# Recurrence kernel: two convolutions moved to the chunk's tail tap by tap, state updates in pairs

## The chip, the cores and the metric

The kernel runs on one core of a Trainium2 chip. The metric is the device time of one launch in microseconds (us). The profiled execution is one further launch, recorded by the hardware profiler. The engines of the core are named TensorE (PE), VectorE (DVE), ScalarE (ACT), GpSimd (POOL) and SyncE (SP); each has a queue that it works off strictly in the order written.

## The reference, cut to what matters

A pre-norm residual block: a gated linear recurrence over 512 steps for 8 batch rows, and behind it two layers of local attention and a feed-forward part. The change touches the recurrence alone:

```python
q = silu(conv4(x @ Wq.T)); k = silu(conv4(x @ Wk.T)) * DK**-0.5; v = silu(conv4(x @ Wv.T))
a = sigmoid(x @ Wa.T + ba); beta = sigmoid(x @ Wb.T + bb)
for t in range(512):                       # S: [b, 8 heads, 64, 128]
    err = k_t . S - v_t
    S = a_t * S - beta_t * outer(k_t, err)
    o_t = q_t . S
```

conv4 is a causal depthwise convolution of four taps. All values are fp32.

## The kernel before, in words

`recurrence` works through the 512 steps in 16 windows of 32 steps; a window has two chunks of 16 steps (`at.m` 0 and 1, the first and the second half of a window), a chunk four sub-blocks of 4 steps. While a chunk is computed, a part of the next window's projections, convolutions and decays is prepared beside it: in first halves q and k (tiles q0 to q3, k0 to k3), in second halves v (v0 to v7). Each engine has its order written out by hand: `pe_chunk`, `act_chunk`, `pool_chunk`, `dve_chunk`. Engines wait for each other by semaphores, whose counts are worked out by `at.n(per, k)` (per chunk) and `at.w(per, k)` (per window).

In a chunk DVE solves sub-block j (`dve_sub`) and writes its part of W; PE turns W (`pe_turn_w`), ACT copies it to `w_rows` (`act_w`), PE multiplies it with `cross` (`pe_cross`), and DVE's next sub-block starts from that product (`x_done`). The turn of W for j = 1 to 3 also waits for POOL's decay of the older part of W (`pool_decay_w`, `w_decayed`). Between the sub-blocks DVE does convolutions: the last tap comes from ACT with the bias (`act_project`), the other three are three operations on DVE (`dve_conv`), two for tiles that read PSUM ("conv" tiles) and for "raw" tiles (q0, q1, v2, v5) from a copy in SBUF that ACT makes. `CONV_GROUPS` says which tiles are done in which of a chunk's four places: behind the sub-blocks 0, 1 and 2, and the fourth in the tail. ACT applies silu to a group in `act_silu`.

The tail carries the state over to the next chunk. The state S lies in eight banks (f = 0 to 7). PE spreads the decays into the banks (`pe_spread`: banks 0, 1, 4, then 2, 3, then 5, 6, 7), DVE multiplies each with S (`dve_fade`), PE adds the outer products (`pe_update`: banks 0 to 3, then 4 to 7), ACT (banks 0 to 5) and DVE (6, 7) copy them back to SBUF (`act_state`, `dve_state`), PE reads the first and the second half of the state (`pe_state_read`), ACT and DVE copy the results (`act_read`, `dve_read`), PE turns them (`pe_turn_read`), and DVE's `dve_start` of the next chunk follows.

POOL's queue in a second half ends with `pool_coef(nxt, 0)`, `pool_beta_v` in two halves, `pool_cross(nxt)`, `pool_coef(nxt, 1)` and `pool_ends(nxt)`. The first half of `pool_beta_v` waits for the silu of the first 13 convolutions (`V_HALF`), the second for that of all 16 (`V_DONE`); the sixteenth is v5. `dve_sub` of sub-block 0 waits for `end_ready`, which `pool_ends` gives, before it writes W. POOL's `pool_decays` in second halves waits for ACT's last projection of the window (`proj_used`).

`pe_fill` is one matmul without use for the result, just ahead of the turn of W3.

## Time and profile before

| | |
|---|---|
| median of 3 runs | 3962.04 us (3956.72 to 3973.21) |
| profiled execution, own time | 3958.9 us |
| its span in the profile | 3957.1 us |
| PE busy over the span | 3240.5 us (82%) |
| DVE busy | 2484.5 us (63%) |
| ACT busy | 1802.6 us (46%) |
| POOL busy | 1747.0 us (44%) |
| mean granted PE clock | 0.934 |

The span is the time between the first and the last instruction of the profiled execution; some 2 us lie around it. Busy shares are means over stages that differ: the recurrence fills 1516.8 us from 125.8 us on. "PEclk" is the clock granted to PE, 1.00 for 2.4 GHz and 0.50 for 1.2 GHz. The stretches of the first group of rows are the whole recurrence, a first half, the second half behind it, and one of the three longest second halves. In rows of a timeline, "[1.04 <-DVE r_W L951]" says that the engine stood idle for 1.04 us before this row, and what ended it.

### The profile page before, as it was taken

The numbers are of one execution on the slowest core, as the hardware profiler recorded it, in microseconds if no ns is written. First come the engines' busy times: TensorE is split into PE (matmuls) and PEld (weight loads), VectorE is DVE, ScalarE is ACT, GpSimd is POOL, SyncE is SP. The second block draws the span as 40 slices with busy tenths as digits, with TensorE's granted clock in tenths as the row PEclk, the third lists the DMA queues.
The fourth block names the chain that finished last, engine by engine and source line by source line (L and its number), as shares of the span: only waits on it lengthen the run. The fifth ranks groups of instructions, "written<-read, shape, count | busy, mean of one in ns | idle before, by whom it ended". The sixth has DMA issues, their size and how long they took to land. (4 is left out here: it accounts for less than half of the span.)

```text
span 3957.1 us, 70268 instructions
## 1 busy us (share of the span) xinstructions
PE 3240.5 (82%) x25496; PEld 2162.4 (55%) x25496; DVE 2484.5 (63%) x4659; ACT 1802.6 (46%) x3924; POOL 1747.0 (44%) x1911
## 2 busy tenths in 40 slices
PE   4788888888888888699977978889877877788787
PEld 2566666666666666588845354444534435344353
DVE  4788888888888888665565363645527455274552
ACT  3665656666565555444544242433414334143341
POOL 1677777777677677422233140413305133051330
PEclk8999999999899899799989989899988989889988
DMA  5011111111111111233230000000020000000000
GB/s 170 20 31 31 31 31 31 31 46 44 29 34 31 31 31 31 76 106 101 95 101 1 19 4 6 17 1 12 1 76 16 1 33 1 22 12 1 22 1 16
DMA packets 127466, 137.80 MB, mean 35 GB/s; under 512 B 76928, under 2 KB 106768, under 8 KB 120592
## 3 DMA queue, kind: packets, MB, share of 16 engines
q1 hardware_dynamic: 127120, 133.29, 11.1%
q8 instruction: 204, 3.34, 0.4%
q14 instruction: 142, 1.16, 0.1%
HBM read 92.10 MB, written 41.17 MB: 34 GB/s over the span
## 5 line engine op out<-in xcount | busy, mean ns | idle before, releaser
L1580 PE MATMUL f_mm<-f_wqkv,f_X 128*128 128x512 f32 x768 | 364.3, 620 | 97.0 <-ACT f_qk_all L1799 49.8
L1683 PE MATMUL f_mm<-f_cen,f_w 128*128 128x512 f32 x768 | 349.6, 615 | 32.8 <-ACT f_cen L1864 21.6
L1948 POOL TENSOR_TENSOR f_PR<-f_PR,f_rinv 128x1024 f32<-128x1024 f32 (+1 forms) x128 | 214.9, 1679 | 306.4 <-DVE f_rinv L2034 305.2
L903 DVE SCALAR_TENSOR_TENSOR r_conv<-r_p,r_cw,r_conv 128x256 f32<-128x256 f32 x612 | 286.0, 481 | 36.2 <-ACT r_conv L646 21.6
L1924 POOL TENSOR_TENSOR f_qk_all<-f_qk_all,f_sqr_rot 128x1024 f32<-128x1024 f32 x64 | 150.2, 2348 | 338.7 <-DVE f_sqr_rot L1990 338.7
L1580 PEld LDWEIGHTS f_mm<-f_wqkv,f_X 128*128 128x128 f32 x768 | 142.8, 197 | 285.4 <-issue 186.0
L1841 ACT ACTIVATE f_PR<-f_sim,f_nmax 128x256 f32<-128x256 f32 (+1 forms) x512 | 221.7, 445 | 143.4 <-DVE f_nmax L2016 125.7
L1683 PEld LDWEIGHTS f_mm<-f_cen,f_w 128*128 128x128 f32 x768 | 149.9, 197 | 235.5 <-issue 198.4
L1939 POOL TENSOR_TENSOR f_X<-f_x_next,f_X 128x1024 f32<-128x1024 f32 x16 | 30.3, 1895 | 541.6 <-SPq L1741 309.6
L787 POOL TENSOR_TENSOR r_prod<-r_KQ,r_K 128x192 f32<-128x192 f32 (+2 forms) x390 | 198.5, 542 | 106.1 <-PE r_g L516 100.7
L2089 DVE SCALAR_TENSOR_TENSOR f_hid<-f_mm,f_b,f_gel 128x512 f32<-128x512 f32 x96 | 72.1, 751 | 270.4 <-PE f_mm L1683 240.6
L2016 DVE TENSOR_REDUCE f_nmax<-f_sim 128x4 f32<-128x1024 f32 (+1 forms) x128 | 139.6, 1091 | 162.2 <-PE f_sim L1610 151.5
L475 PE MATMUL r_x<-r_cross,r_w_rows 128*128 128x64 f32 x1536 | 189.0, 276 | 37.3 <-ACT r_w_rows L675 37.3
L1897 ACT ACTIVATE f_gel<-f_mm,f_b 128x512 f32<-128x512 f32 x96 | 66.0, 687 | 329.4 <-PE f_mm L1683 329.3
L475 PEld LDWEIGHTS r_x<-r_cross,r_w_rows 128*128 128x128 f32 x1536 | 178.7, 191 | 57.1 <-issue 57.1
L1426 POOL TENSOR_TENSOR g_og<-g_z,g_sg 128x512 f32<-128x512 f32 x64 | 81.3, 1271 | 275.0 <-ACT g_sg L1237 275.0
L947 DVE TENSOR_TENSOR r_tmp<-r_coef,r_x 128x384 f32<-128x384 f32 (+2 forms) x384 | 192.9, 502 | 13.2
L675 ACT ACTIVATE r_w_rows<-r_t 128x512 f32<-128x512 f32 x256 | 138.5, 595 | 109.3 <-PE r_t L459 108.2
L646 ACT ACTIVATE r_conv<-r_p,r_cb,r_cw 128x256 f32<-128x256 f32 x272 | 145.9, 561 | 88.1 <-PE r_p L434 87.0
L1690 PE MATMUL f_mm<-f_hid,f_w 128*128 128x512 f32 x384 | 168.6, 595 | 17.5 <-DVE f_hid L2089 17.5
L948 DVE TENSOR_TENSOR r_x<-r_x,r_tmp 128x384 f32<-128x384 f32 (+2 forms) x384 | 170.6, 444 | 13.2
L1605 PE MATMUL f_sim<-f_KT,f_QT 64*128 64x256 f32 (+1 forms) x1024 | 150.9, 420 | 31.0 <-ACTq L1844 31.0
(232 smaller groups left out, 8523.2 us busy)
## 6 DMA issues: line engine op xcount, KB each, us to landing
g_o_in<-o_d SPq DMA_DIRECT2D x18, 1024.0 KB, 6.0
r_bt<-beta_d SPq DMA_DIRECT2D x17, 1024.0 KB, 6.9
o_d<-r_V SPq DMA_DIRECT2D x16, 1024.0 KB, 4.6
r_btk<-betak_d SPq DMA_DIRECT2D x34, 256.0 KB, 5.1
r_xn_w<-xn_d SPq DMA_DIRECT2D x18, 256.0 KB, 6.1
g_xn_in<-xn_d SPq DMA_DIRECT2D x18, 256.0 KB, 2.7
x_d<-g_x SPq DMA_DIRECT2D x17, 256.0 KB, 4.2
xf_d<-g_xf SPq DMA_DIRECT2D x17, 256.0 KB, 2.0
```

The costliest lines, as they stand in the source:

```text
L475: mm = pe.matmul(flat(j % 2).rearrange("p (k h n) -> p h k n", k=2, h=2)[:, :, :, g * 16:(g + 1) * 16], w_rows[:, g, :], cross[:, j - 1, : ...
L787: ins = pool.tensor_tensor(pr[:, :, :, PAIR[i]], KQ[:, par, :, at.m, :, j * ST + i + 1:(j + 1) * ST].rearrange("p c k t -> p k c t"), Kw[: ...
L903: ins = dve.scalar_tensor_tensor(out=conv[:, s, :, :], in0=src[:, :, tap:tap + WT], scalar=c_w[:, cc, tap:tap + 1], in1=conv[:, s, :, :], ...
L947: own.run(dve.tensor_tensor(tmp[:, :, :, 0:n], c, w, ALU.mult))
L948: own.run(dve.tensor_tensor(x[:, :, :, i + 1:], x[:, :, :, i + 1:], tmp[:, :, :, 0:n], ALU.add))
L1580: m = pe.matmul(b.ps[:, :], X[:, u, k, off:off + P], w_qkv[:, k, kind * INNER:(kind + 1) * INNER], start=(k == 0), stop=(k == KC - 1))
L1605: pe.matmul(b.ps[:, hh, i, lo:], QT[rows, u, hp, t * P:(t + 1) * P], KT[rows, u, hp, (t - 1) * P + lo:(t + 1) * P], start=(i == 0), stop=F ...
L1683: m = pe.matmul(b.ps[:, :], w_1[:, k, col:col + P], cen[:, u, k, :], start=(k == 0), stop=(k == KC - 1))
L1690: m = pe.matmul(b.ps[:, :], w_2[:, i, m_ * P:(m_ + 1) * P], hid[:, i, :], start=(i == 0), stop=(i == HIDT - 1))
L1841: nc.scalar.activation(PR[:, k % 4, h4, lo:], b.ps[:, hh, i, lo:], ACT.Exp, bias=nmax[:, k % 2, h4:h4 + 1], accum_out=rsum[:, k % 2, h4:h4 ...
L1924: own.order(pool.tensor_tensor(r, r, rot.rearrange("p (h d) -> p h d", d=D), ALU.add), s["rot_used"], n(it, TT, i + 1))
L1948: pool.tensor_tensor(pr, pr, ri, ALU.mult).then_inc(s["scaled"], 1)
```

## The change

The grouping of convolutions changes: q0 and v5, raw tiles, go from behind sub-block 2 to the tail. In the tail DVE does the convolutions tap by tap (`dve_tap`): in both halves of a window the first tap of the first tile lies between the fades of banks 4 and 5, and the two others behind the fade of bank 7. In first halves two taps of the second tile (q1) lie between the copies of the state and the copy of the read, and its last tap behind that. PE updates banks 0 and 1, then spreads banks 5, 6, 7, then updates banks 2 and 3; `upd_done` counts three instead of two per chunk, and ACT's copies of banks 0 and 1 wait for the first update alone. ACT does two of the three projections of slot 1 (or 4) ahead of the block diagonal. ACT's silu of the tail group in second halves (v5) comes behind its copies of banks 4 and 5. POOL's queue stays as it is.

```diff
@@ -250,8 +250,8 @@
     TILES = [tile for slot in SLOT for tile in slot]
     SLOT_AT = [sum(len(slot) for slot in SLOT[:n]) for n in range(len(SLOT) + 1)]
 
-    CONV_GROUPS = ((("k", 0), ("k", 1)), (("k", 2), ("k", 3)), (("q", 2), ("q", 3), ("q", 0)), (("q", 1),),
-                   (("v", 0), ("v", 1)), (("v", 3), ("v", 4), ("v", 2)), (("v", 6), ("v", 7), ("v", 5)), ())
+    CONV_GROUPS = ((("k", 0), ("k", 1)), (("k", 2), ("k", 3)), (("q", 2), ("q", 3)), (("q", 0), ("q", 1)),
+                   (("v", 0), ("v", 1)), (("v", 3), ("v", 4), ("v", 2)), (("v", 6), ("v", 7)), (("v", 5),))
     CONVS = [key for group in CONV_GROUPS for key in group]
     NT, NCONV, NRAW = len(TILES), len(CONVS), 4
     TILE_OF = [next(i for i, tile in enumerate(TILES) if tile[:2] == key) for key in CONVS]
@@ -411,7 +411,7 @@
 
             @block.tensor
             def _(pe):
-                init((pe, proj_done, NT), (pe, gq_done, 4), (pe, turned_w, 8), (pe, x_done, 3), (pe, upd_done, 2),
+                init((pe, proj_done, NT), (pe, gq_done, 4), (pe, turned_w, 8), (pe, x_done, 3), (pe, upd_done, 3),
                      (pe, xs_done, 2),  (pe, spread_done, 3), (pe, gram_done, 1), (pe, kt_done, 2))
 
         def pe_project(pe, at, slot):
@@ -602,10 +602,11 @@
             pe_spread(pe, at, (2, 3))
             pe_fill(pe, at, 1)
             pe_turn_w(pe, at, 3)
-            pe_update(pe, at, (0, 1, 2, 3))
+            pe_update(pe, at, (0, 1))
             pe.wait_ge(w_copied, at.n(8, 8))
             pe.wait_ge(o_copied, at.n(4, 4))
             pe_spread(pe, at, (5, 6, 7))
+            pe_update(pe, at, (2, 3))
             pe_state_read(pe, at, 0)
             pe_update(pe, at, (4, 5, 6, 7))
             pe_state_read(pe, at, 1)
@@ -620,9 +621,9 @@
         def conv_slot(i):
             return 4 + RAW_TILES.index(i) % 3 if i in RAW_TILES else CONV_OF[i] % 4
 
-        def act_project(act, at, slot):
+        def act_project(act, at, slot, lo=0, hi=None):
             par = at.par
-            for i in range(SLOT_AT[slot], SLOT_AT[slot + 1]):
+            for i in range(SLOT_AT[slot], SLOT_AT[slot + 1])[lo:hi]:
                 kind, n, mode, bank = TILES[i]
                 act.wait_ge(proj_done, at.w(NT, i + 1))
                 ps = P_PS[bank]
@@ -689,7 +690,7 @@
 
         def act_state(act, at, f):
             r, b4 = divmod(f, 4)
-            act.wait_ge(upd_done, at.n(2, 1 + f // 4))
+            act.wait_ge(upd_done, at.n(3, (1, 1, 2, 2, 3, 3)[f]))
             s = S[:, 16 * r:16 * r + 16, :].rearrange("p (g b) v -> p g b v", b=4)[:, :, b4, :]
             nc.scalar.activation(s, S_PS[f].rearrange("p (g v) -> p g v", g=4), ACT.Copy).then_inc(s_act, 1)
 
@@ -708,7 +709,7 @@
         def act_k_rows(act, at, first=False):
             nxt = at.next()
             if not first:
-                act.wait_ge(upd_done, at.n(2, 2, back=1))
+                act.wait_ge(upd_done, at.n(3, 3, back=1))
             for half in range(2):
                 act.wait_ge(kt_done, nxt.n(2, half + 1))
                 nc.scalar.activation(k_rows[:, nxt.cp, 4 * half:4 * half + 4, :],
@@ -744,8 +745,9 @@
             act_w(act, at, 0)
             act_out(act, at, 0)
             act_coef(act, at, 2)
+            act_project(act, nwin, slot + 1, 0, 2)
             act_block_diag(act, own, at)
-            act_project(act, nwin, slot + 1)
+            act_project(act, nwin, slot + 1, 2)
             act_coef(act, at, 3)
             act_w(act, at, 1)
             act_out(act, at, 1)
@@ -764,11 +766,11 @@
             act_out(act, at, 3)
             for f in range(4):
                 act_state(act, at, f)
-            if at.m == 1:
-                act_silu(act, nwin, group + 3)
             act_read(act, at, 0)
             for f in (4, 5):
                 act_state(act, at, f)
+            if at.m == 1:
+                act_silu(act, nwin, group + 3)
             act_read(act, at, 1)
             if at.m == 0:
                 act_silu(act, nwin, group + 3)
@@ -888,22 +890,25 @@
             own.settle()
 
 
-        def dve_conv(dve, own, at, group, lo=0, hi=None):
-            cis = range(GROUP_AT[group], GROUP_AT[group + 1])
-            for ci in cis[lo:hi]:
-                i = TILE_OF[ci]
-                s, cc = conv_slot(i), conv_column(i)
-                if TILES[i][2] == RAW:
-                    dve.wait_ge(raw_ready, at.w(NRAW, RAW_TILES.index(i) + 1))
-                    src = raw[:, s - 4, :, :]
-                else:
-                    src = P_PS[TILES[i][3]][:, 0:B * (TH - 1)].rearrange("p (b t) -> p b t", b=B)
-                dve.wait_ge(proj_used, at.w(NT, i + 1))
+        def dve_tap(dve, own, at, group, n, tap):
+            ci = GROUP_AT[group] + n
+            i = TILE_OF[ci]
+            s, cc = conv_slot(i), conv_column(i)
+            if TILES[i][2] == RAW:
+                dve.wait_ge(raw_ready, at.w(NRAW, RAW_TILES.index(i) + 1))
+                src = raw[:, s - 4, :, :]
+            else:
+                src = P_PS[TILES[i][3]][:, 0:B * (TH - 1)].rearrange("p (b t) -> p b t", b=B)
+            dve.wait_ge(proj_used, at.w(NT, i + 1))
+            ins = dve.scalar_tensor_tensor(out=conv[:, s, :, :], in0=src[:, :, tap:tap + WT],
+                                           scalar=c_w[:, cc, tap:tap + 1], in1=conv[:, s, :, :],
+                                           op0=ALU.mult, op1=ALU.add)
+            own.run(ins) if tap else ins.then_inc(conv_done, 1)
+
+        def dve_conv(dve, own, at, group):
+            for n in range(len(CONV_GROUPS[group])):
                 for tap in (2, 1, 0):
-                    ins = dve.scalar_tensor_tensor(out=conv[:, s, :, :], in0=src[:, :, tap:tap + WT],
-                                                   scalar=c_w[:, cc, tap:tap + 1], in1=conv[:, s, :, :],
-                                                   op0=ALU.mult, op1=ALU.add)
-                    own.run(ins) if tap else ins.then_inc(conv_done, 1)
+                    dve_tap(dve, own, at, group, n, tap)
 
         def dve_scale_read(dve, at, r, hh, lo, hi, out):
             ps = XS_PS[r][hh].rearrange("p (c k t) -> p k c t", c=16, k=2)[:, :, :, lo:hi]
@@ -962,7 +967,7 @@
 
         def dve_state(dve, at, f):
             r, b4 = divmod(f, 4)
-            dve.wait_ge(upd_done, at.n(2, 2))
+            dve.wait_ge(upd_done, at.n(3, 3))
             s = S[:, 16 * r:16 * r + 16, :].rearrange("p (g b) v -> p g b v", b=4)[:, :, b4, :]
             dve.tensor_copy(s, S_PS[f].rearrange("p (g v) -> p g v", g=4)).then_inc(s_dve, 1)
 
@@ -984,15 +989,22 @@
             dve_sub(dve, own, at, 2)
             dve_conv(dve, own, nwin, group + 2)
             dve_sub(dve, own, at, 3)
+            last = group + 3
             for f in range(5):
                 dve_fade(dve, at, f)
-            dve_conv(dve, own, nwin, group + 3, 0, 1)
+            dve_tap(dve, own, nwin, last, 0, 2)
             for f in range(5, 8):
                 dve_fade(dve, at, f)
-            dve_conv(dve, own, nwin, group + 3, 1)
+            dve_tap(dve, own, nwin, last, 0, 1)
+            dve_tap(dve, own, nwin, last, 0, 0)
             for f in (6, 7):
                 dve_state(dve, at, f)
+            if at.m == 0:
+                dve_tap(dve, own, nwin, last, 1, 2)
+                dve_tap(dve, own, nwin, last, 1, 1)
             dve_read(dve, at)
+            if at.m == 0:
+                dve_tap(dve, own, nwin, last, 1, 0)
             own.settle()
```

## Rows read from the trace of the kernel before

**Rows 1.** By stretch: length; busy us of PE, PEld, DVE, ACT, POOL; PEclk; DMA

```profile
125.81:1642.60 1516.79, 1273.40 (x15836) 990.09 (x15835) 1268.01 (x2496) 905.00 (x1791) 1109.17 (x1531) 0.97 0.11 31
...
407.78:453.87 46.09, 38.46 (x497) 29.74 (x496) 39.39 (x78) 28.07 (x57) 33.12 (x46) 1.00 0.23 64
453.87:500.71 46.84, 38.48 (x497) 29.74 (x496) 39.80 (x78) 28.49 (x57) 35.73 (x49) 1.00 0.01 2
...
1019.16:1070.05 50.89, 43.35 (x498) 34.06 (x497) 39.80 (x79) 28.93 (x57) 35.75 (x49) 0.87 0.01 2
```

**Rows 2.** Timeline (start us, duration, engine, line, operation), DVE, first half

```profile
426.66 0.62 DVE L939 TENSOR_TENSOR r_x<-r_x,r_dec 128x384 f32<-128x384 f32 x1 [1.68 <-PE r_x L475]
...
434.31 2.61 DVE L903 SCALAR_TENSOR_TENSOR r_conv<-r_raw,r_cw,r_conv 128x256 f32<-128x256 f32 x3
...
441.21 0.42 DVE L951 TENSOR_TENSOR r_W<-r_x,r_end 128x256 f32<-128x256 f32 x1
```

**Rows 3.** Timeline, PE and its weight load, the same first half

```profile
421.10 1.21 PE L434 MATMUL r_p<-r_xn_w,r_wk 128*128 128x280 f32 x4 [1.01 <-ACT r_conv L646]
...
433.16 1.97 PE L475 MATMUL r_x<-r_cross,r_w_rows 128*128 128x64 f32 x16 [0.34 <-ACT r_w_rows L675]
...
436.98 0.30 PEld L524 LDWEIGHTS r_p<-r_dec_t,r_pick 32*128 32x128 f32 x4 [0.23 <-DVE r_conv L903]
...
439.52 1.12 PE L572 MATMUL r_t<-r_wq,r_id 128*128 128x512 f32 x2
441.69 1.09 PE L459 MATMUL r_t<-r_id,r_W 128*128 128x128 f32 x8 [1.04 <-DVE r_W L951]
```

**Rows 4.** Timeline, POOL, the same first half

```profile
438.66 1.59 POOL L813 TENSOR_TENSOR r_W<-r_W,r_dec 128x768 f32<-128x768 f32 x1
```

**Rows 5.** Timelines of DVE and of PE, the second half that follows

```profile
480.76 3.02 DVE L903 SCALAR_TENSOR_TENSOR r_conv<-r_raw,r_cw,r_conv 128x256 f32<-128x256 f32 x3
...
479.55 1.97 PE L475 MATMUL r_x<-r_cross,r_w_rows 128*128 128x64 f32 x16 [0.34 <-ACT r_w_rows L675]
...
488.53 1.09 PE L459 MATMUL r_t<-r_id,r_W 128*128 128x128 f32 x8 [1.03 <-DVE r_W L951]
```

**Rows 6.** Timeline, POOL, the same second half

```profile
477.06 0.67 POOL L820 TENSOR_TENSOR r_a<-r_A 128x256 f32<-128x256 f32 x1 [0.92 <-ACT r_conv L646]
...
486.33 1.60 POOL L813 TENSOR_TENSOR r_W<-r_W,r_dec 128x768 f32<-128x768 f32 x1
...
489.12 4.97 POOL L861 TENSOR_TENSOR r_V<-r_V,r_bt 128x512 f32<-128x512 f32 x4
494.02 3.49 POOL L843 TENSOR_TENSOR r_cross<-r_gram,r_rmask 128x256 f32<-128x256 f32 x6
...
499.91 0.91 POOL L834 TENSOR_TENSOR r_end<-r_a,r_A 128x256 f32<-128x256 f32 x1
```

**Rows 7.** Timelines of ACT and of PE, tail of the first half

```profile
442.38 0.60 ACT L675 ACTIVATE r_w_rows<-r_t 128x512 f32<-128x512 f32 x1 [3.33 <-PE r_t L459]
...
444.08 0.38 PE L565 MATMUL r_p<-r_w_rows,r_k_rows 32*128 32x128 f32 x2 [1.30 <-DVE r_g L961]
...
445.08 0.28 PE L524 MATMUL r_t<-r_dec_t,r_pick 32*128 32x128 f32 x2
...
447.53 0.22 PE L498 MATMUL r_p<-r_KQ,r_bd_k 128*32 128x32 f32 x2 [1.38 <-ACT r_S L694]
```

**Rows 8.** Timelines of ACT, end of the second half, and DVE, next chunk's W0

```profile
497.35 0.59 ACT L694 ACTIVATE r_S<-r_t 128x512 f32<-128x512 f32 x1
...
505.64 0.42 DVE L951 TENSOR_TENSOR r_W<-r_x,r_end 128x256 f32<-128x256 f32 x1
```

**Rows 9.** DVE's read copy (timeline), and all raw taps (min/median/max ns)

```profile
452.81 0.69 DVE L973 COPY r_prod<-r_p 128x512 f32<-128x512 f32 x1 [1.51 <-PE r_p L505]
...
L903 DVE SCALAR_TENSOR_TENSOR r_conv<-r_raw,r_cw,r_conv x204: 476/794/1254, 85.5 to 1621.6; 128x256 f32<-128x256 f32 x102
```

**Rows 10.** Timeline, DVE, the first chunk

```profile
132.43 0.43 DVE L951 TENSOR_TENSOR r_W<-r_x,r_end 128x256 f32<-128x256 f32 x1 [1.73 <-POOL r_end L834]
```

## The prediction

> **What bounds the kernel now.** I read the page first: the span is 3957.1 us, and the change touches the recurrence alone, 1516.8 us of it in 32 chunks [rows 1]. Then the stretches, one per chunk: an undisturbed window of two chunks takes 46.09 + 46.84 = 92.93 us at the full granted clock (1.00 is the 2.4 GHz level) [rows 1]. 16 of them would be 1486.9 us; the other 29.9 us go with chunks in which the granted clock fell to 1.2 GHz for a while, as the one of 50.89 us at a mean of 0.87 [rows 1]. Then the timelines of each engine. In a chunk the four sub-blocks are one chain: VectorE (DVE) solves a sub-block and writes W, TensorE (PE) turns it, ScalarE (ACT) copies, PE multiplies, DVE goes on. The convolutions stand between the sub-blocks on DVE and cost something only where they end after PE's product.
>
> **1. The raw convolution leaves sub-block 3's way (q0, v5).** First half of a window: its taps run at 434.31 for 2.61 us, so that sub-block 3 starts at 436.9 [rows 2], but PE's product had ended at 433.16 + 1.97 = 435.1 [rows 3]. The start gains 1.8 us. What comes next is the turn of W3, at 441.69 [rows 3], which needs three things. DVE's W3 would be at 441.63 - 1.8 = 439.8 [rows 2]. POOL's decay of W ends at 438.66 + 1.59 = 440.25 [rows 4]. PE's own queue ahead of the turn ends with the fill at 439.52 + 1.12 = 440.64, 0.23 us of which its weight load waited for the same convolution, so 440.4 [rows 3]. PE is now last, at 440.4: gain 1.3 us of the 1.8. Second half: the taps end at 480.76 + 3.02 = 483.8, the product had ended at 479.55 + 1.97 = 481.5 [rows 5]: 2.3 us. But POOL's decay ends at 486.33 + 1.60 = 487.93 [rows 6], the turn was at 488.53 [rows 5]: only 0.6 us are left.
>
> **2. ACT evacuates two projections before the block diagonal.** PE waits 1.01 us for ACT before the third projection of the slot, at 421.10 [rows 3], since ACT copies the block diagonal first. With that gone PE turns W1 about 0.9 us earlier. In the first half DVE idles 1.68 us for the product that follows [rows 2], so that the chunk gains 0.95 us (between 0.56, where ACT's copies of coefficients become last, and 1.1), and PE's and POOL's queues move with it. In the second half DVE has three convolutions there and gains nothing; but POOL's decays, which waited 0.92 us for ACT's last projection [rows 6], start about 0.6 us earlier, and POOL was last at the turn: 0.6 us. So the turn of W3 comes 1.3 + 0.95 = 2.25 us earlier in the first half, 0.6 + 0.6 = 1.2 us in the second.
>
> **3. Updates in pairs.** Before, the update of all four starts 2.39 us after the turn (444.08 - 441.69), behind the fourth fade, and the first read at 5.84 us (447.53) [rows 7]. Now the pair needs the first half of ACT's w_rows, at 442.38 + 0.60 - 441.69 = 1.29 us [rows 7], and fades that are done by then. How long half an update takes the trace doesn't show. An update of four row groups takes 445.08 - 444.08 = 1.0 us and the spread of three about the same per step [rows 7], so two groups cost between 0.5 and 1.0; I take 1.0, since fewer groups didn't shorten the spread. Then: 1.3, pair 1.0, spread 0.9, pair 1.0 and 0.15 to its end, ACT's two copies 1.1 (0.49 apart, 0.60 the last [rows 8]): 5.45 us against 5.84. Gain 0.4 us per chunk; with 0.5 us per pair it would be 1.4. The copies of the first two banks are hidden beside spread and second pair. The fades of banks 5 to 7 wait for the spread, which ends 1 us earlier; between them stand one or two raw taps, on DVE's idle time. The second update isn't due before 6.7 us, the fades end at about 5.3.
>
> **4. q1 tap by tap around the last read copy (first half only).** Two raw taps go into the gap of 1.51 us before DVE's copy of the read [rows 9]. A raw tap took 476 ns at least, 794 in the middle, 1254 at most [rows 9]: two are 1.0 to 1.6 us, hidden or nearly. The third stands between that copy and the next chunk's first operation, which waits for PE's turn of the read anyway: the tap's 0.48 to 0.8 us run beside that turn. I charge 0.1 us per window; wholly uncovered it would be 0.8.
> The Trainium skill (SBUF — State Buffer, "SBUF: two separate sides") says that DVE with two SBUF inputs and GpSimd lock each other out for a whole instruction. A tap that starts behind one of POOL's operations of 0.91 us [rows 6] would take 1.4 us, and three of them would cost some 1.5 us a window; the middle of 204 taps, 794 ns, speaks for less.
>
> **5. The wait that comes in.** v5's convolution is the sixteenth, and POOL's second half of beta times V waits for its silu. Behind it in POOL's queue stand cross, the coefficients and the ends. Now beta runs at 489.12, right behind the coefficients, and the ends are done at 499.91 + 0.91 = 500.82 [rows 6]; W0 of the next chunk, which needs them, is written at 505.64 [rows 8]: a cushion of 4.8 us. In the changed kernel v5's silu stands behind ACT's copies of banks 4 and 5, which end at 497.35 + 0.59 = 497.94, that is 9.4 us after the turn at 488.53 [rows 5, 8]; less 0.4 (step 3), plus 0.42 for the silu: 9.45. Then POOL: half of 4.97 us for beta, and 500.82 - 494.02 = 6.8 us from cross to ends [rows 6], 9.3 us in all: ready 18.75 us after the turn. W0 could be written at 505.64 - 488.53 = 17.1, less 0.4, so 16.7. DVE waits 2.0 us, once per window, with its whole chain behind it; 1.7 to 2.6 if POOL runs slower beside DVE. Such a wait is in the trace once: 1.73 us for r_end in the first chunk [rows 10].
>
> **Sum.** Per window 2.25 + 1.2 + 0.8 - 0.1 - 2.0 = 2.15 us, by 16: 34 us. The low clock costs 29.9 us now. Where it fell in the tail PE had idled before and after a turn; steps 1 and 3 fill most of that idle time, the wait of step 5 opens another. I take 6 us back, with ends of 25 us back and 35 us more. 40 us off the profiled execution's 3958.9 us give 3919; its time is 3 us under the median of 3962.0, so 3922.
>
> **Rivals.**
> A. POOL's wait eats the gain. It breaks even at a wait of 4.15 us instead of 2.0. That would be if beta, cross and ends were slowed by half beside DVE's copies, or the taps of v5 delayed the silu. For it: nine operations in a row, all behind one wait. Against: POOL's operations in the trace hardly differ between stretches (cross 3.49 us here). With a partial form, also that of locked taps in step 4, the time is 3942 to 3965.
> B. Slower: the clock. At 1.2 GHz a step of an update takes 0.21 us instead of 0.11, and there are now three bursts in a row before the first read. If every second half lost what the longest of them lost, 50.89 - 46.84 = 4.05 us [rows 1], and every first half the half of it, 6.1 us a window, that would be 97 us against 30 now: 3962 - 34 + 67 = 3995. It decides from a loss of 4 us a window on.
> C. The low clock all but vanishes, since PE has no idle time around the turn: 34 + 25 us off, 3903.
>
> **Chances.** Forecast 0.5, C 0.18, A 0.19, B 0.13. The range goes from 3885 (C with cheap half updates) to 3966 (A's end). 0.5% is about what can be told from no change, 20 us here: faster 0.68, same 0.18, slower 0.14.
>
> **What would show it.** Sub-block 3 starts right behind PE's product; the turn of W3 has no idle time of PE before it in first halves and follows POOL's decay in second ones; the first update starts 1.3 us after the turn; DVE shows 16 waits for POOL's r_end of about 2 us before W0. Wrong would be: waits for r_end over 4 us, a first read later than 5.84 us after the turn at full clock, or a mean granted clock of the recurrence under 0.97 [rows 1].

## The result, and the profile after

The changed kernel takes 3916.41 us (median of 4 runs, 3914.14 to 3919.91), the kernel before 3959.38 us (3951.55 to 3973.21, 4 runs): a ratio of 0.9886, with a 95% interval of 0.9864 to 0.9909. 3922 us had been forecast. The profiled execution took 3919.91 us with a span of 3918.1; the mean granted clock was 0.939 (before 0.934).

Stretches of the changed kernel, columns as in [rows 1]: the whole recurrence; a first half, the second half behind it, the next first half; and a piece of the last one's tail.

```profile
49.65:1608.32 1558.67, 1321.59 (x16164) 1022.01 (x16164) 1266.51 (x2552) 943.34 (x1853) 1137.49 (x1561) 0.97 0.12 35
496.07:541.82 45.75, 39.46 (x497) 30.51 (x496) 39.57 (x79) 27.89 (x55) 39.90 (x58) 1.00 0.23 65
541.82:587.31 45.49, 39.40 (x497) 30.65 (x497) 38.74 (x79) 29.16 (x58) 29.05 (x38) 1.00 0.01 2
587.31:634.17 46.86, 40.76 (x497) 31.59 (x496) 38.69 (x79) 27.91 (x55) 39.71 (x58) 0.96 0.22 63
...
627.10:630.50 3.40, 3.14 (x80) 2.46 (x63) 0.91 (x2) 1.28 (x3) 3.40 (x6) 0.50 0.02 5
```

The first line counts from the first instruction of the recurrence, its filling included, so it isn't the 1516.8 us of [rows 1]. For comparison I take the time from the start of the first chunk to that of the thirty-second (the first operation of `dve_start` in each): 1466.8 us before, 1426.9 after, 39.9 less. The rest of the profiled executions lies outside: 3.4 us more ahead of the first chunk, 2.5 us less behind the start of the thirty-second, so that the spans differ by 39.0 us; the medians differ by 43. At full clock a window now takes 45.75 + 45.49 = 91.24 us against 92.93 [rows 1], 1.69 less; over 15 windows, that is 25 us. The first chunk, which has no silu of v5 to wait for and has lost its own wait [rows 10], is 3 us shorter (47.20 and 44.05). The other 11 us come from the clock. Low clock is now found in 12 of the 16 first halves, always as in the last two lines: some 3.4 us at 1.2 GHz late in the tail, 1.1 to 1.3 us each, 14 us together; before, 26 us went that way. Ahead of the first chunk the span lost 3.4 us (it starts at 129.2 us, before at 125.8). That start lay between 124.1 and 129.4 us in the traces of these kernels, with longer or shorter stretches of low clock in the filling; I count it as no part of the change. The lost wait of the first chunk belongs to it: where the first chunk started at 125.5 to 125.9 us (e6, e13 and e14 below), the wait for r_end was 1.75 to 1.80 us, and where it started at 127.5 us or later there was none. So some 1.5 us of the first chunk's 3 are not the change's either.

DVE, W of sub-block 0 in that first half (timeline), and then, from the view of that source line, how long DVE waited there in all (us, times).

```profile
502.98 0.43 DVE L956 TENSOR_TENSOR r_W<-r_x,r_end 128x256 f32<-128x256 f32 x1 [2.01 <-POOL r_end L836]
...
  POOL r_end L836: 30.0, 15
```

What POOL did ahead of it, and ACT's silu of v5 (timelines of POOL and of ACT, tail of the second half before).

```profile
485.24 2.69 POOL L863 TENSOR_TENSOR r_V<-r_V,r_bt 128x512 f32<-128x512 f32 x2
493.67 2.51 POOL L863 TENSOR_TENSOR r_V<-r_V,r_bt 128x512 f32<-128x512 f32 x2 [5.74 <-ACT r_V L671]
496.14 3.47 POOL L845 TENSOR_TENSOR r_cross<-r_gram,r_rmask 128x256 f32<-128x256 f32 x6
...
502.00 0.88 POOL L836 TENSOR_TENSOR r_end<-r_a,r_A 128x256 f32<-128x256 f32 x1
...
493.17 0.42 ACT L671 ACTIVATE r_V<-r_conv 128x256 f32<-128x256 f32 x1
```

POOL stands for 5.74 us in front of the second half of beta times V, until v5's silu, and then works through beta, cross, coefficients and ends without a gap until 502.88; DVE goes on 0.1 us later. It is the wait of step 5, in each window whose predecessor prepares it.

PE around the turn of W3 (timeline, updates and reads; the spreads between are left out): first half, then second half.

```profile
528.72 1.13 PE L572 MATMUL r_t<-r_wq,r_id 128*128 128x512 f32 x2
529.68 1.04 PE L459 MATMUL r_t<-r_id,r_W 128*128 128x128 f32 x8
531.06 1.05 PE L565 MATMUL r_p<-r_w_rows,r_k_rows 32*128 32x128 f32 x14 [0.34 <-DVE r_g L966]
...
532.89 1.06 PE L565 MATMUL r_g<-r_w_rows,r_k_rows 32*128 32x128 f32 x16
535.23 0.22 PE L498 MATMUL r_p<-r_KQ,r_bd_k 128*32 128x32 f32 x2 [1.28 <-ACT r_S L695]
...
575.40 1.06 PE L459 MATMUL r_t<-r_id,r_W 128*128 128x128 f32 x8 [0.57 <-issue]
576.81 1.05 PE L565 MATMUL r_p<-r_w_rows,r_k_rows 32*128 32x128 f32 x14 [0.34 <-ACT r_w_rows L676]
...
580.97 0.22 PE L498 MATMUL r_p<-r_KQ,r_bd_k 128*32 128x32 f32 x2 [1.28 <-ACT r_S L695]
```

In the first half the turn follows PE's own fill without idle time, 33.61 us into the chunk (before 441.69 - 407.78 = 33.91). In the second half it stands at 33.58 (before 34.66), behind POOL's decay, which ended at 573.70 + 1.60 = 575.30 (timeline of POOL). The first update starts 1.38 and 1.41 us after the turn, the first read 5.55 and 5.57. From the turn to the next chunk it takes 12.14 us in the first half and 11.91 in the second; both were 12.18 [rows 1, 3, 5].

DVE in the second half and in the tail of the first (timeline).

```profile
573.79 0.42 DVE L956 TENSOR_TENSOR r_W<-r_x,r_end 128x256 f32<-128x256 f32 x1
574.13 1.28 DVE L966 TENSOR_TENSOR r_p<-r_S,r_p 128x512 f32<-128x512 f32 x2
575.33 1.29 DVE L966 TENSOR_TENSOR r_g<-r_S,r_g 128x512 f32<-128x512 f32 x2
...
532.15 1.22 DVE L903 SCALAR_TENSOR_TENSOR r_conv<-r_raw,r_cw,r_conv 128x256 f32<-128x256 f32 x1
...
538.91 1.87 DVE L903 SCALAR_TENSOR_TENSOR r_conv<-r_raw,r_cw,r_conv 128x256 f32<-128x256 f32 x2
540.81 0.69 DVE L978 COPY r_prod<-r_p 128x512 f32<-128x512 f32 x1
541.42 0.47 DVE L903 SCALAR_TENSOR_TENSOR r_conv<-r_raw,r_cw,r_conv 128x256 f32<-128x256 f32 x1
```

DVE's W3 is ready at 574.21, 1.2 us before the turn at 575.40, and the four fades of banks 0 to 3 end at 576.62, ahead of ACT's rows. Before, W3 was written right before the turn, in first halves at 441.63 for 441.69 [rows 2, 3]. In the read copy's row the idle time of 1.51 us [rows 9] is gone: the two taps fill it.

### The profile page after: what moved, and what is told of

It reads as the page before. It is cut to its first block and busy times, and to the rows that moved or that the text cites. A ratio compares the mean times of both kernels' runs of the same rounds, so it can differ in the third digit from the quotient of the medians.

```text
span 3918.1 us, 70860 instructions
## 1 busy us (share of the span) xinstructions
PE 3251.5 (83%) x25496; PEld 2169.6 (55%) x25496; DVE 2457.7 (63%) x4659; ACT 1810.7 (46%) x3924; POOL 1744.9 (45%) x1911
## 5 line engine op out<-in xcount | busy, mean ns | idle before, releaser
L1853 ACT ACTIVATE f_PR<-f_sim,f_nmax 128x256 f32<-128x256 f32 (+1 forms) x512 | 221.7, 445 | 145.0 <-DVE f_nmax L2028 125.8
```

Of the source, the lines that this page charges most:

```text
L1853: nc.scalar.activation(PR[:, k % 4, h4, lo:], b.ps[:, hh, i, lo:], ACT.Exp, bias=nmax[:, k % 2, h4:h4 + 1], accum_out=rsum[:, k % 2, h4:h4 ...
```

## The experiments

Medians are of 4 runs, those of e2 and e12 of 6; the ratios are to 7 or 9 runs of the kernel before on the same chip. "Chunk time" is the length at full clock of a first and a second half. Where nothing else is said, the edit is made to the changed kernel. Of longer edits the main lines are shown, with "..." for what is left out.

Beside the medians, one trace of each version says how much of its time lies in the recurrence. "Chunks" is the time from the start of the first chunk to that of the thirty-second, "behind" what follows, where no version differs, and "low" the number of these 31 chunks with some 1.2 GHz in them:

| version | chunks (us) | behind (us) | low |
|---|---|---|---|
| before | 1466.8 | 2364.6 | 18 |
| the change | 1426.9 | 2362.1 | 12 |
| e1_pool_order | 1400.8 | 2354.8 | 8 |
| e2_act_undone | 1448.7 | 2361.1 | 14 |
| e3_pairs_undone | 1404.2 | 2361.2 | 1 |
| e4_act_alone | 1444.8 | 2354.7 | 7 |
| e5_silu_later | 1513.9 | 2364.1 | 25 |
| e6_fill | 1427.8 | 2357.1 | 5 |
| e10_v5_back | 1410.3 | 2365.1 | 5 |
| e11_convs_alone | 1427.3 | 2361.5 | 7 |
| e12_pairs_alone | 1489.7 | 2360.3 | 20 |
| e13_pool_whole | 1386.0 | 2357.0 | 0 |
| e14_pool_whole_tap | 1396.4 | 2355.4 | 11 |

The part behind varies by 10 us, and the kernel before had medians of 3959.4 to 3971.2 us beside the different runs. A difference between two versions' medians is therefore uncertain by some 10 us, and what the low clock did is known from one execution of each.

**e1_pool_order: the wait of step 5 taken away.** In second halves POOL does cross, coefficients and ends ahead of the second half of beta.

```diff
             if at.m == 1:
                 pool_beta_v(pool, own, nwin, 0)
-                pool_beta_v(pool, own, nwin, 1)
...
             pool_ends(pool, own, nxt)
+            if at.m == 1:
+                pool_beta_v(pool, own, nwin, 1)
```

> The changed kernel with one edit: in second halves POOL does cross, the coefficients and the ends before the second half of beta times V, so that v5's silu holds up none of them. Theory (the wait for v5 costs 2.0 us a window through W0): the 2.0 us of waiting for r_end before W0 vanish, W0 is written 5.35 us after a first half's start instead of 7.33, and 16 x 2.0 = 32 us go: about 3884 us. Rival (the wait only moves: DVE's first operations need beta times V, or POOL's products come too late): DVE shows a wait of similar length for another of POOL's results, and the time stays within 8 us of 3916.

Measured: 3885.75 us (3884.89 to 3887.21), ratio 0.9797 [0.9766, 0.9827], 31 us under the change, 26 of them in the chunks. Two stretches, and DVE's W of sub-block 0 in the first of them (timeline):

```profile
1213.88:1258.03 44.15, 39.16 (x497) 30.64 (x496) 39.23 (x78) 27.75 (x55) 33.22 (x47) 1.00 0.24 67
1258.03:1303.54 45.51, 39.41 (x497) 30.67 (x497) 39.46 (x80) 29.18 (x58) 34.80 (x48) 1.00 0.01 2
...
1218.81 0.42 DVE L957 TENSOR_TENSOR r_W<-r_x,r_end 128x256 f32<-128x256 f32 x1
```

W0 is written without a wait, as before the change, and first halves lose 1.6 us, not 2.0: counted from W0, sub-block 2 starts 0.5 us later than in the change. During the wait PE works its projections off. In e1 W0 is ready 5.3 us into the chunk, and its turn starts at 6.02 us, right behind the projections in PE's queue; in the change the turn follows W0 at 7.39 us, only 1.4 us later, behind 1.22 us of PE's idle time. Later on the tail is 0.15 us longer in the change, and so a wait of 2.0 us had a price of 1.6. The low clock stays about where it was in size, but it stands in the tails of seven second halves and in one first half.

**e5_silu_later: the same wait made longer.** v5's silu goes behind ACT's second copy of the read.

```diff
             for f in (4, 5):
                 act_state(act, at, f)
-            if at.m == 1:
-                act_silu(act, nwin, group + 3)
             act_read(act, at, 1)
-            if at.m == 0:
-                act_silu(act, nwin, group + 3)
+            act_silu(act, nwin, group + 3)
```

> The changed kernel with v5's silu put behind ACT's copy of the second read: the suspected wait is lengthened by a known amount. ACT gets to it about 2.4 us later. Theory (the silu's end sets POOL's ends and these set W0): DVE's wait for r_end grows from 2.0 to 4.3 us in each of 16 windows, 16 x 2.3 = 37 us: about 3953 us. Rival (other waits behind W0 hide a part): less than 20 us more.

Measured: 4006.1 us (4003.78 to 4008.91), ratio 1.0097 [1.0065, 1.0129], 90 us over the change. A first half and ten microseconds of it, two of DVE's operations, the second W0, and PE behind it (timelines):

```profile
416.02:467.87 51.85, 43.83 (x497) 34.07 (x496) 39.25 (x78) 28.16 (x55) 41.97 (x59) 0.90 0.20 57
...
426.00:436.00 10.00, 10.00 (x35) 7.57 (x34) 8.28 (x18) 3.26 (x7) 5.81 (x11) 0.50 0.73 187
...
418.54 0.43 DVE L929 TENSOR_TENSOR r_x<-r_x,r_V 128x256 f32<-128x256 f32 x1 [1.15 <-POOL r_V L860]
...
425.19 0.43 DVE L953 TENSOR_TENSOR r_W<-r_x,r_end 128x256 f32<-128x256 f32 x1 [3.18 <-POOL r_end L833]
...
425.67 1.68 PE L459 MATMUL r_t<-r_id,r_W 128*128 128x128 f32 x8 [3.47 <-DVE r_W L953]
427.27 3.65 PE L475 MATMUL r_x<-r_cross,r_w_rows 128*128 128x64 f32 x16
```

W0 came 9.17 us into the chunk, in the change 6.91: 2.3 us more, as expected. DVE's idle time lies in two places now, 1.15 us for V and 3.18 us for the ends, 4.3 us together. Over 15 windows that accounts for 34 us. The rest is the clock: PE now stands idle for 3.47 us, and behind that the granted clock was 0.50 for ten microseconds (the product took 3.65 us, before 1.97). All 15 first halves behind such a wait had a stretch like this (one of them of 7 us) and became 50.6 to 51.9 us long, and ten second halves had 3.4 us at 1.2 GHz in the tail. So the wait has a second price, which step 5 put at nothing and the sum only in the wide ends of its clock term. It isn't tied to the longer wait alone: in the change none of the 15 first halves fell to 1.2 GHz behind the wait of 2.0 us, but six did in e2, six in e11, five in e6 and one in e3, with the same wait.

**e2_act_undone and e4_act_alone: the order on ACT.** The first puts the block diagonal ahead of all three projections again (its edit is shown); the second makes the new order the only change to the kernel before.

```diff
-            act_project(act, nwin, slot + 1, 0, 2)
             act_block_diag(act, own, at)
-            act_project(act, nwin, slot + 1, 2)
+            act_project(act, nwin, slot + 1)
```

> The changed kernel with ACT's order undone: block diagonal first, then the three projections of slot 1 or 4. Theory (step 2: 0.95 us in first halves through DVE's wait for the product of sub-block 1, 0.6 us in second ones through POOL's decays): first halves 1.0 us longer between W1 and sub-block 2, the turn of W3 0.6 us later in second halves, 16 x 1.55 = 25 us: about 3941 us. Rival (the order is hidden once DVE waits for POOL's ends at the start of first halves): the first halves keep their length and at most 10 us come, about 3926.

> The kernel before with ACT's new order alone (two projections ahead of the block diagonal). Theory (PE's wait for ACT delays the product of sub-block 1, which first halves wait for; in second halves DVE has a third convolution there, and W3 is last at the turn): sub-block 2 starts 0.5 to 0.95 us earlier in first halves, nothing in second ones, 16 x 0.7 = 11 us off the kernel before. Rival (the order pays in both halves): 20 us or more.

Measured: without the order 3939.26 us (3928.29 to 3948.99), ratio 0.9926 [0.9901, 0.9952]; the order alone 3927.33 us (3918.63 to 3933.88), ratio 0.9876 [0.9846, 0.9906]. A second and a first half of the order alone:

```profile
457.69:504.09 46.40, 38.62 (x497) 29.77 (x496) 39.36 (x79) 28.49 (x57) 35.76 (x49) 1.00 0.01 2
504.09:549.75 45.66, 38.55 (x497) 29.77 (x496) 39.44 (x79) 28.08 (x57) 33.16 (x47) 1.00 0.23 65
```

Against 46.84 and 46.09 [rows 1] that is 0.44 and 0.43 us, 14 us in all. The chunks of its trace are 22 us shorter than before, so that some 8 us are clock; the rest of the 44 us between the medians lies outside the recurrence or in how the executions of the kernel before differ, and no run separates these. The order alone is thus as fast as the whole change by the intervals. It pays in both halves, but half of what step 2 gave the first. On the changed kernel its removal costs 0.3 and 0.5 us, 12 in all, and six first halves had 1.2 GHz between W0 and sub-block 2 besides, behind the wait for W0, at 2 us each, while the tails kept about as much low clock as they had. This is how the loss of 23 us came near the expected 25, with a smaller term and more clock.

**e3_pairs_undone and e12_pairs_alone: the updates.** The first updates banks 0 to 3 at once again, the second makes the pairs the only change to the kernel before.

```diff
-            pe_update(pe, at, (0, 1))
+            pe_update(pe, at, (0, 1, 2, 3))
             pe.wait_ge(w_copied, at.n(8, 8))
             pe.wait_ge(o_copied, at.n(4, 4))
             pe_spread(pe, at, (5, 6, 7))
-            pe_update(pe, at, (2, 3))
             pe_state_read(pe, at, 0)
...
-            act.wait_ge(upd_done, at.n(3, (1, 1, 2, 2, 3, 3)[f]))
+            act.wait_ge(upd_done, at.n(2, 1 + f // 4))
```

> The changed kernel with the updates of banks 0 to 3 in one piece again, ahead of the spread of banks 5 to 7, and two counts of upd_done per chunk. Theory (step 3: a pair costs as much PE time as four banks, the gain is only the earlier start): the first read comes 0.2 to 0.4 us later at full clock, 32 x 0.3 = 10 us: about 3926 us, if the low clock stays as it is. Rival (the split gains nothing, since without it the one update could start 1.9 us after the turn and saves a burst): within 5 us of 3916. Second rival (PE's longer idle time brings the low clock back around the turn of W3): over 15 us longer, with stretches at 1.2 GHz that begin 2 to 3 us after the turn.

> The kernel before with the updates in pairs alone. The run with the pairs undone in the changed kernel was 22 us faster, since there the fades are done before w_rows and the split only adds a burst on PE. Theory (the split pays where DVE's W3 is last at the turn, so that the fourth fade ends 2.36 us behind it, as in both halves of the kernel before): the first read comes 0.3 to 0.5 us earlier at full clock, 32 x 0.4 = 13 us off, or more if the low clock shrinks with PE's idle time behind the turn. Rival (the split costs a burst wherever it stands): 10 us or more on top of the kernel before.

Measured: without pairs 3894.51 us (3887.69 to 3896.11), ratio 0.9813 [0.9781, 0.9846], 22 us under the change; pairs alone 3963.12 us (3954.48 to 3975.93), ratio 0.9967 [0.9946, 0.9988]. Without pairs: a second and a first half, then PE in a second half (the turn, the first of the sixteen rows of the update, the first read) and the start of the update in a first half:

```profile
535.75:580.54 44.79, 38.58 (x497) 29.83 (x497) 38.78 (x79) 29.09 (x58) 29.06 (x38) 1.00 0.01 2
580.54:626.28 45.74, 38.65 (x497) 29.64 (x496) 39.75 (x78) 27.82 (x55) 39.95 (x58) 1.00 0.23 65
...
659.88 1.07 PE L459 MATMUL r_t<-r_id,r_W 128*128 128x128 f32 x8 [0.58 <-issue]
661.28 0.38 PE L565 MATMUL r_p<-r_w_rows,r_k_rows 32*128 32x128 f32 x2 [0.34 <-ACT r_w_rows L675]
...
664.72 0.22 PE L498 MATMUL r_p<-r_KQ,r_bd_k 128*32 128x32 f32 x2 [1.37 <-ACT r_S L694]
...
525.59 0.38 PE L565 MATMUL r_p<-r_w_rows,r_k_rows 32*128 32x128 f32 x2 [0.96 <-DVE r_g L965]
```

In second halves the whole update starts 1.40 us after the turn, released by ACT and not by a fade, and the first read comes at 4.84 us instead of 5.57: the chunk is 0.7 us shorter. In first halves the update waits for the fourth fade until 2.0 us after the turn and the chunk is as long as with pairs. So once the convolution has left sub-block 3's way, pairs gain nothing in one half and cost a burst in the other. Low clock took 2 us in all, where it takes 14 in the change. In the kernel before, where the update starts at 2.39 us, pairs alone save 0.24 us in a first half (45.85) and 0.24 in a second (the last line's stretch ends 0.06 us after the next chunk's start at 704.74, so that the chunk took 46.60):

```profile
462.07:513.91 51.84, 44.57 (x497) 35.31 (x496) 39.78 (x78) 29.41 (x57) 35.74 (x49) 0.86 0.01 2
612.29:658.14 45.85, 39.29 (x497) 30.53 (x495) 39.38 (x78) 27.86 (x57) 33.07 (x46) 1.00 0.23 65
658.14:704.80 46.66, 39.36 (x498) 30.66 (x497) 39.86 (x79) 28.65 (x57) 35.53 (x49) 1.00 0.01 2
```

That is 0.5 us a window, 8 us in all, as much as lies between the medians (3963.12 and 3971.18 on that chip), and less than the 13 expected. This trace, however, is of the slowest of the six executions: 20 of its chunks had low clock, as the first of these lines has, and its chunks took 23 us more than those of the kernel before. Whether pairs alone bring low clock in general isn't settled by it.

**e11_convs_alone: the convolutions moved, both other parts undone.** The edits of e2 and e3 together.

> The change without ACT's order and without the pairs: the kernel before with q0 and v5 moved to the tail tap by tap. Theory (the parts that moved the convolutions gain 1.3 us at the turn in first halves and 0.6 in second ones, plus 0.7 us a second half since the fades are done before w_rows, and pay 2.0 us at W0): about 0.6 us a window at full clock, plus what the low clock gives back: 3935 to 3950 where the kernel before has 3962. Rival (the move of the convolutions carries most of the change's 43 us): under 3930.

Measured: 3908.68 us (3903.2 to 3918.81), ratio 0.9861 [0.9845, 0.9878]. By the intervals that is the same as the whole change, and it is the rival's figure (under 3930), not the theory's: first halves broke even, where 0.7 us more were expected, and second ones gained 1.6 us, where it was 1.3. Chunk times are 46.07 and 45.26 us. With e3 and the change it gives the full-clock time of a window step by step: 92.93 before, 91.33 with the convolutions, 90.53 with ACT's order too, 91.24 with the pairs.

**e10_v5_back: only q0 moved.** v5 goes back behind sub-block 2, so that no wait for its silu is left.

```diff
-                   (("v", 0), ("v", 1)), (("v", 3), ("v", 4), ("v", 2)), (("v", 6), ("v", 7)), (("v", 5),))
+                   (("v", 0), ("v", 1)), (("v", 3), ("v", 4), ("v", 2)), (("v", 6), ("v", 7), ("v", 5)), ())
...
-            dve_tap(dve, own, nwin, last, 0, 1)
-            dve_tap(dve, own, nwin, last, 0, 0)
+            if at.m == 0:
+                dve_tap(dve, own, nwin, last, 0, 1)
+                dve_tap(dve, own, nwin, last, 0, 0)
```

> The changed kernel with v5 alone back behind sub-block 2 of second halves; q0 stays in the tail. Theory (v5's move gains 0.6 us at the turn of W3 beside the order of ACT, and costs 2.0 us of waiting at W0): the wait for r_end vanishes, first halves are 1.6 us shorter, second ones 0.6 to 1.1 us longer, 16 x 0.8 = 13 us under the changed kernel's 3916: about 3903. Rival (v5's move is worth what it costs): within 5 us of 3916.

Measured: 3905.95 us (3899.94 to 3906.42), ratio 0.9819 [0.9794, 0.9845]. Chunk times 44.17 and 46.22 us: the window is 0.85 us shorter than in the change. The comparison with e1 shows what v5's move brings in its own half, 46.22 - 45.51 = 0.7 us. Its wait costs 1.6 us in the next one, so that with POOL's queue left as it is, the move of v5 is a loss.

**e6_fill: PE's idle time ahead of the first read filled**, by one matmul whose result nobody uses.

```diff
             pe_update(pe, at, (2, 3))
+            pe.wait_ge(s_act, at.n(6, 1))
+            pe.matmul(P_PS[0][:, :], id_sb[:, :], w_q[:, 0, :], start=True, stop=True)
             pe_state_read(pe, at, 0)
```

> The changed kernel with one matmul more on PE, without use for the result, into the bank of bank 0 once ACT has copied it, in the 1.28 us in which PE waits for ACT's copies before the first read of the state. Theory (the low clock of the changed kernel, 11 first halves of 16 with 1.2 GHz from 5.5 to 6.2 us after the turn on, comes of PE's idle time before that read, which the second burst of the pair leaves behind it): the low clock vanishes from the tails, 11 x 1.2 = 13 us off 3916, about 3903. Rival (it comes of what PE does, short matmuls of few rows and not idle time, or of the later wait for the copies of banks 4 to 7): within 5 us of 3916, the stretches at 1.2 GHz still there.

Measured: 3912.03 us (3910.54 to 3915.22), ratio 0.9875 [0.9859, 0.9892]. Two first halves:

```profile
493.32:541.72 48.40, 43.35 (x499) 33.08 (x498) 39.28 (x79) 27.81 (x55) 39.76 (x58) 0.93 0.21 61
...
587.26:632.96 45.70, 40.52 (x499) 30.83 (x498) 39.46 (x79) 27.96 (x55) 39.88 (x58) 1.00 0.23 65
...
502.14 3.14 PE L475 MATMUL r_x<-r_cross,r_w_rows 128*128 128x64 f32 x16 [0.32 <-ACT r_w_rows L678]
```

No tail had 1.2 GHz any more, so PE's idle time ahead of the read had a part in it. It isn't the whole cause: the same 1.28 us stood in all second halves of the change, none of which fell, and e3 has 1.37 us there and no fall in any tail. And five of the first halves now got a stretch of 1.2 GHz behind the wait for W0 (the last line: 3.14 us for the product of 1.97), at 2.7 us each. The time from the first chunk to the thirty-second was 1427.8 us, as in the change (1426.9); the 4 us between the medians don't lie there.

**e13_pool_whole: the two good edits together**, POOL's order of e1 and the whole update of e3.

> The changed kernel with both corrections: POOL's ends ahead of the second half of beta times V, and the update of banks 0 to 3 in one piece. Theory (the two costs are independent): first halves 44.2 us, second ones 44.8 us, 89.0 us a window at full clock and hardly any low clock, against 92.1 a window on the average of the changed kernel: 16 x 3.1 = 50 us, about 3867. Rival (one correction uncovers what the other gained, or the low clock comes in at another place): 3885 or more.

Measured: 3869.95 us (3867.13 to 3870.67), ratio 0.9731 [0.9707, 0.9755]: the fastest version of this study, 46 us under the change. Two stretches, then DVE and POOL at the start of the first of them (timelines) and the sum of that wait over the run:

```profile
484.04:528.62 44.58, 38.63 (x497) 29.62 (x496) 39.76 (x78) 27.79 (x55) 35.27 (x48) 1.00 0.24 67
528.62:573.42 44.80, 38.60 (x497) 29.85 (x497) 39.49 (x80) 29.08 (x58) 34.06 (x48) 1.00 0.01 2
...
486.28 0.43 DVE L932 TENSOR_TENSOR r_x<-r_x,r_V 128x256 f32<-128x256 f32 x1 [0.87 <-POOL r_V L862]
...
483.68 2.49 POOL L862 TENSOR_TENSOR r_V<-r_V,r_bt 128x512 f32<-128x512 f32 x2
...
  DVE r_x L932: 13.2, 15
```

From the first chunk to the thirty-second the clock was never granted at 1.2 GHz. The next limit shows already: with the tail of second halves 0.7 us shorter, DVE waits 0.87 us for the half of beta times V that now ends POOL's queue.

**e14_pool_whole_tap: e13, and q1's first tap ahead of DVE's two copies of the state.**

```diff
             dve_tap(dve, own, nwin, last, 0, 0)
+            if at.m == 0:
+                dve_tap(dve, own, nwin, last, 1, 2)
             for f in (6, 7):
                 dve_state(dve, at, f)
             if at.m == 0:
-                dve_tap(dve, own, nwin, last, 1, 2)
                 dve_tap(dve, own, nwin, last, 1, 1)
```

> The changed kernel with POOL's ends ahead of the second half of beta times V, the update of banks 0 to 3 whole, and one more edit: q1's first tap stands ahead of DVE's copies of banks 6 and 7, in DVE's idle time, not behind them. Theory (two raw taps of up to 0.94 us each beside POOL delay DVE's copy of the second read by 0.35 us and the next chunk by 0.2 to 0.3): 16 x 0.25 = 4 us under the 3870 of the kernel without this edit. Rival (the tap slows the fades or the copies ahead of it by as much): within 2 us of 3870.

Measured: 3880.71 us (3879.02 to 3885.08), ratio 0.9799 [0.9783, 0.9815]. It is 11 us slower than e13, where 4 less were expected. In first halves the copies of banks 6 and 7 start 8.38 us after the turn, 0.46 later than in e13, where the idle time before them was 0.45 us; first halves got 0.1 us longer at full clock (44.7 us), and six of them had low clock near their end, which e13 had nowhere. The idle time before those copies wasn't large enough for a tap beside POOL's work.

## Why the forecast held, step by step

**Steps 1 and 2, the turn of W3.** Counted from W0, so without the wait of step 5, the turn came 0.30 + 1.98 = 2.28 us earlier in first halves (forecast 2.25) and 1.08 in second ones (forecast 1.2). PE's own queue became last in the one and POOL's decay in the other, as said. The split between the steps was wrong for the first half, though. ACT's order was worth 0.43 us there (e4), not 0.95: ACT's copies become last (in e4 PE's product of sub-block 1 waits 0.46 us for ACT's w_rows), and my lower bound of 0.56 would have been the better value. About 0.5 us came from the wait itself, behind which PE had no projections left in the way: without it (e1) the turn comes 1.75 us earlier than before. Two misses cancelled, which is luck. In second halves 0.44 stood against 0.6, and the convolution's 0.6 was met: the turn of e11 stands 0.58 us earlier than before.

**Step 3, the pairs.** The update started at 1.4 us and the first read at 5.55 us after the turn (5.45 forecast), so that the row looks right; the gain over the tail of before was 0.27 us in second halves (0.4). What failed is the start of 2.39 us that I compared with. It holds where DVE writes W3 at the turn. Step 1 itself moves W3 1.2 us ahead of the turn in second halves, and the fades with it, so that a whole update would have started at 1.4 us too (e3). Against that the pairs cost 0.7 us a window, 11 us, and some 12 us of low clock, where the sum had them as 0.8 us a window of gain. This is the term that was wrong in sign. That step 1's own gain is larger than I gave it (the tail of second halves is 11.18 us in e11, against 12.18) hid this in the total.

**Step 4, q1's taps.** First halves' tails are 0.23 us longer than second ones' (12.14 and 11.91); I had charged 0.1; in e1, without the wait, the difference is 0.07 (11.98 and 11.91). The first raw tap of the tail took 1.22 us beside POOL's operation of 2.38 us, the last 0.47 us at 541.42, where POOL stood idle; the middle over all 204 raw taps was 614 ns (474 to 1260), before 794 [rows 9]. Slow taps, as step 4 feared them, were there and hardly reached the path.

**Step 5, the wait.** 2.0 us in 15 windows (30.0 us in all), forecast 2.0; it was 16 windows in the forecast, but the first chunk has no such wait. Its price was 1.6 (e1). It was the largest cost of the change, and one of order alone: POOL's ends don't need V.

**The clock.** 11 us came back, 6 forecast, within its ends. The forecast's reason was that steps 1 and 3 fill PE's idle time around the turn. For steps 1 and 2 the runs agree: without the pairs 2 us of low clock are left of 26 (e3). For step 3 they show the opposite, since with the pairs it is 14 again. That the size stayed within the ends came of two large terms of opposite sign, and is luck. What remained stood behind the 1.28 us of idle time ahead of the first read; filling it took it out of the tails (e6).

**The sum.** 1.69 us a window at full clock against 2.15 (25 us against 34), 3 us in the first chunk that no step had, and 11 us of clock against 6: 39.9 us in the chunks against 40. The total was nearer than its parts, and that is luck too.

**The rivals.** A, a wait that eats the gain: it lasted 2.0 us, not 4.15, and POOL's operations behind the silu, 13 of them and not nine, ran at the speed of [rows 6] (cross 3.47 us, 3.49 before). B, the clock: not in second halves, where I had put most of it, but in first ones, at 1.1 to 1.3 us each; that the pairs bring it (e3) is this rival's reason on a small scale. e5 shows it at the wait: 2.3 us more there, and 90 us are lost. C, the low clock gone: nearly half of it went; in e13 all of it.

**Left open.** Which of equal chunks fall to 1.2 GHz isn't explained: in the changed kernel first halves whose reads start at 535.23 us and 626.47 us show the same 1.28 us of idle time and the same work before it, and only the second one fell. The runs show where it starts, and that a matmul in the gap (e6) or the update in one piece (e3) takes it away, the latter with the gap still there. How much of e13's lead over e1 and e3 is clock and how much order can be told only roughly: at full clock its window is 0.3 us shorter than e1's and 1.1 than e3's.

## What to carry to other kernels

When several edits of a change meet at one point, cost each against the chain as the others leave it: here the move of the convolution had already taken away the lateness that the split update was made for. When work is moved behind a wait in an ordered queue, look at what stands behind it and needs nothing of it; putting that in front brought 31 us by the medians, 26 of them in the chunks, for a few lines. A wait on a chain that feeds TensorE has two prices, its length and the clock after it, and the second can be the larger.

## What the runs showed of the hardware

Fewer row groups don't shorten an update (a row group: the 32 partitions that one bank's matmuls read, 32*128 in the rows). The pair took 1.16 us (531.06 to 532.22) for 16 matmuls over two row groups, the update of four banks in e3 1.18 us for 32 matmuls over four.

TensorE's clock fell from 2.4 to 1.2 GHz behind short idle times amid a busy stretch, 1.28 us ahead of the read in the changed kernel, and behind 3.47 us in e5 it was granted at 1.2 GHz for ten microseconds. It didn't fall behind each of them: 12 of the 31 tails of the change fell, all with the same 1.28 us. The read and what followed, in a chunk without and in one with the fall:

```profile
535.38 1.16 PE L505 MATMUL r_p<-r_S,r_KQ 64*32 64x128 f32 x64
...
626.62 1.60 PE L505 MATMUL r_p<-r_S,r_KQ 64*32 64x128 f32 x64
```

A raw tap on DVE, which reads two inputs from SBUF, took from 0.47 to 1.26 us by what POOL did beside it. In the changed kernel the 83 raw taps with POOL idle beside them took 474 to 486 ns, and the 120 that had POOL at work for more than half of their time 510 to 1260. The taps of the "conv" tiles, which read one input from PSUM, hardly varied (min/median/max ns):

```profile
L903 DVE SCALAR_TENSOR_TENSOR r_conv<-r_p,r_cw,r_conv x612: 472/483/486, 73.5 to 1582.5; 128x256 f32<-128x256 f32 x153
L903 DVE SCALAR_TENSOR_TENSOR r_conv<-r_raw,r_cw,r_conv x204: 474/614/1260, 86.1 to 1595.6; 128x256 f32<-128x256 f32 x102
```

The Trainium skill (SBUF — State Buffer, "SBUF: two separate sides") says that VectorE with two SBUF inputs and a GpSimd instruction that reads SBUF lock each other out for an instruction. These rows and those of 532.15 and 541.42 agree with it.
